# Conditional residual kernel: ScalarE's table load, its DMAs and the order of its work

## The chip, the cores and the metric

One core of one Trainium2 chip. The metric is the device time of one execution in microseconds; the kernel before has a median of 60.5 us over 3 runs (59.7 to 60.53).

## The reference

x is (8, 512, 256): 8 samples, 512 tokens, 256 channels. Two residual layers are applied to it, each with a weight that depends on the sample through cond (8 values a sample):

```
w_bot = einsum('bg,got->bot', cond, weight * mask)          # 8 experts, 256 x 256
x = x + einsum('bnt,bot->bno', x, w_bot) + bias
out  = einsum('btc,oc->bto', x, W_base) + b_base
h    = einsum('btc,erc->bter', x, As)                       # 8 experts of rank 16
lora = einsum('bter,eor,be->bto', h, Bs, cond)
x = x + out + lora * 2.0
```

All arrays are float32.

## The kernel before

Per sample b both layers are folded into one 256 x 256 matrix: W0(b) is the identity plus the mixed and masked weight of layer 0, W1(b) the identity plus W_base plus the LoRA product, and M(b) is their product. The output is M(b) applied to x(b), plus one bias for each sample. Exactness comes from splitting: each operand is written as hi + lo in the fp32r type, and `product` (L441) makes hi·hi, then hi·lo (the middle product), then lo·hi, with optional waits ahead of the second and the third.

**TensorE** (L439) runs 28 warm-up matmuls, `lora(0)`, `lora(1)`, `mixed(0..3)`, `lora(2)`, `mixed(4)`, `mixed(5)`, `lora(3)`, `mixed(6)`, `mixed(7)`, then the merges of samples 0 and 1 in halves with `lora(4)` between them, `apply(0)`, a small bias product, and for b = 1 to 7: `merge(b+1)`, `apply(b)`, `lora(b+4)`. `mixed(q)` (L473) mixes the eight experts for one eighth of W0's columns, for all samples; it needs `pack_in[q]`. `lora(b)` (L456) makes B times A scaled by cond. `merge(b)` (L498) makes M(b) in PSUM, and waits for W0_hi, W1_lo, the earlier M_lo, and ahead of its third products W0_lo. `apply(b)` (L506) multiplies M by x and waits for M_hi and x_lo, and ahead of its third products for M_lo.

**ScalarE** (L222) issues five input DMAs (factors B, `rest`, the base matrix, packs 3 and 5), makes A_hi for samples 0 to 5 (`a_hi`, L224), then W1_hi, W0_hi and x_hi pieces of the first samples. In the loop at L290, iteration b does in order m_hi(b+1), a_hi(b+5) where it is 6 or 7, x_hi(b+2), out0(b), w1_hi(b+3) where it is 4 or more, w0_hi(b+3). w0_hi(b) (L235) waits until GpSimd has added the identity to W0(b) (`eye_done`). out0 (L255) adds the bias to the first half of the output channels and writes it to SBUF; out0(0) waits for `bias_done`.

**VectorE** (L309) sets `warm`, splits B, makes A_lo for samples 0 to 4 (`a_lo`, L313), the masked W0 tiles (`w0`, L327) and W1 tiles (`w1`, L319) out of PSUM, then x_lo (L338) and M_lo (L346), three dot products for the bias, and bias_sb (L420). Its loop at L423 does, for b = 1 to 7, out1(b-1), a_lo(b+4), w1(b+3), x_lo(b+1), m_lo(b+1).

**GpSimd** (L171) adds the identity to the base matrix, makes W1_lo (`w1_lo`, L184) and W0_lo (`w0_lo`, L192), and `eye` (L198) adds the identity to W0. Its loop at L215 does w0_lo(b+2), eye(b+3), w1_lo(b+3). w1_lo(b) waits for w1_hi(b) of ScalarE, w0_lo(b) for w0_hi(b).

**SyncE** (L143) issues factors A, `head`, packs 1, 2, 4, 6, 7 and the x tiles with the bias rows behind the first, and then all stores.

Of the kernel before, what the change touches and what calls it, by code (L numbers as in the profile page):

```python
# [5 lines left out]
def conditional_residual_kernel(nc: bass.Bass, head: bass.AP, rest: bass.AP, packs: bass.AP, factors_A: bass.AP,  # L6
# [8 lines left out]
    ACT = mybir.ActivationFunctionType  # L15

    P = 128
    NB, _, XW = xT.shape
# [8 lines left out]
    NQ = C // TQ  # L27
    MIXW = P
    EXPW = KQ * C
    PACKW = EXPW + NT * TQ  # L30
    SCALING = 32.0 / 16
    EARLY = 6
    LEAD = 4
    XBUF = 4
    W1BUF = 4
# [4 lines left out]
    cut = MIXW + C  # L40

    with ExitStack() as ctx:
        def sb(name, shape, dt=f32):
            return ctx.enter_context(nc.sbuf_tensor(name, shape, dt))
# [8 lines left out]
        packs_sb = sb("packs_sb", [P, MIXW + NQ * PACKW])  # L53
# [18 lines left out]
        x_sb = sb("x_sb", [P, NB, NT, TOK])  # L72

        warm = sb("warm", [P, 128], bf16)
        ident = sb("ident", [P, P])
        row_products = sb("row_products", [P, C])
        A_bias0 = sb("A_bias0", [P, 1])
# [65 lines left out]
        @block.sync  # L143
        def _(sp):
            sp.dma_start(lora_sb[:, 0:OBT], factors_A).then_inc(lora_arrived, 16)
            sp.dma_start(packs_sb[:, 0:cut], head).then_inc(mix_in, 16)
            for q in (1, 2, 4, 6, 7):
                at = MIXW + q * PACKW
                sp.dma_start(packs_sb[:, at:at + PACKW], packs[q - 1]).then_inc(pack_in[q], 16)
            for b in range(NB):  # L150
                sp.dma_start(x_sb[:, b], xT[b].rearrange("p (j n) -> p j n", j=NT)).then_inc(x_in[b], 16)
                if b == 0:
                    sp.dma_start(rows_sb[:, :, :], rows.rearrange("p (j c) -> p j c", j=NT + 1)).then_inc(rows_in, 16)

            for b in range(NB):
                for j in range(NT):
                    if b < NB - 1 or j < NT - 1:
                        sp.wait_ge(out_done[j], b + 1)
                        sp.dma_start(outT[b, j], out_sb[:, b % 2, j, :]).then_inc(stored[b % 2][j], 16)

            sp.wait_ge(last_done, 1)
            sp.dma_start(outT[NB - 1, 1, :, 0:TOK // 2],
                         out_sb[:, 1, 1, 0:TOK // 2]).then_inc(stored[1][1], 16)
            sp.wait_ge(out_done[1], NB)
            sp.dma_start(outT[NB - 1, 1, :, TOK // 2:TOK],
                         out_sb[:, 1, 1, TOK // 2:TOK]).then_inc(stored[1][1], 16)
            for i in range(2):
                for j in range(NT):
                    sp.wait_ge(stored[i][j], 16 * (NB // 2 + (i == 1 and j == 1)))
# [52 lines left out]
        @block.scalar  # L222
        def _(act):
            def a_hi(b):  # L224
                nc.scalar.activation(A_hi[:, b], A_er, ACT.Copy,
                                     scale=cond_er[:, b:b + 1]).then_inc(ahi_done, 1)

            def w1_hi(b):
                act.wait_ge(w1_done, b + 1)

                if b >= W1BUF:
                    act.wait_ge(merge_mm, b - W1BUF + 1)
                nc.scalar.activation(W1_hi[:, b % W1BUF], W1[:, b % W1BUF], ACT.Copy).then_inc(w1hi_done, 1)  # L233

            def w0_hi(b):  # L235

                act.wait_ge(eye_done, b - 1)
                act.wait_ge(merge_mm, b - 1)
                nc.scalar.activation(W0_hi[:, b % 2], W0[:, b], ACT.Copy).then_inc(w0hi_done, 1)  # L239

            def m_hi(b):
                act.wait_ge(merge_mm, b + 1)

                if b >= 2:
                    act.wait_ge(apply_mm, 2 * (b - 1))
                nc.scalar.activation(M_hi[:, b % 2], ps_merge[b % 2][:, :, :], ACT.Copy).then_inc(mhi_done, 1)  # L246

            def split_x_hi(b):
                act.wait_ge(x_in[b], 16)

                if b >= XBUF:
                    act.wait_ge(apply_mm, 2 * (b - XBUF + 1))
                nc.scalar.activation(x_hi[:, b % XBUF], x_sb[:, b], ACT.Copy).then_inc(xhi_done, 1)  # L253

            def out0(b):  # L255
                act.wait_ge(apply_mm, 2 * b + 1)
                if b == 0:
                    act.wait_ge(bias_done, 1)

                if b >= 2:  # L260
                    act.wait_ge(stored[b % 2][0], 16 * (b // 2))
                nc.scalar.activation(out_sb[:, b % 2, 0, :], ps_out[b % 2 * NT][:, :], ACT.Identity,  # L262
                                     bias=bias_sb[:, 0, b:b + 1]).then_inc(out_done[0], 1)

            act.dma_start(lora_sb[:, OBT:OBT + C], factors_B).then_inc(B_arrived, 16)
            act.dma_start(packs_sb[:, cut:MIXW + PACKW], rest).then_inc(pack_in[0], 16)
            act.dma_start(base_sb[:, :, :], base.rearrange("p (j o) -> p j o", j=NT)).then_inc(base_in, 16)
            for q in (3, 5):
                at = MIXW + q * PACKW
                act.dma_start(packs_sb[:, at:at + PACKW], packs[q - 1]).then_inc(pack_in[q], 16)  # L270

            act.wait_ge(lora_arrived, 16)
            a_hi(0)
            for b in range(1, EARLY):
                a_hi(b)
            w1_hi(0)
            w1_hi(1)

            act.wait_ge(eye_first, 1)
            nc.scalar.activation(W0_hi[:, 0:2, :, 0:H], W0[:, 0:2, :, 0:H], ACT.Copy).then_inc(ramp_hi, 1)  # L280
            w1_hi(2)
            split_x_hi(0)
            for b in range(2):
                act.wait_ge(eye_second, 1)
                nc.scalar.activation(W0_hi[:, b, :, H:C], W0[:, b, :, H:C], ACT.Copy).then_inc(ramp_hi, 1)
            w1_hi(3)
            m_hi(0)
            split_x_hi(1)
            w0_hi(2)
            for b in range(NB):  # L290
                if b + 1 < NB:
                    m_hi(b + 1)
                if EARLY <= b + 5 < NB:
                    a_hi(b + 5)
                if b + 2 < NB:
                    split_x_hi(b + 2)
                out0(b)
                if 4 <= b + 3 < NB:
                    w1_hi(b + 3)
                if b + 3 < NB:  # L300
                    w0_hi(b + 3)

            b = NB - 1
            act.wait_ge(apply_mm, 2 * b + 2)
            act.wait_ge(stored[b % 2][1], 16 * (b // 2))
            nc.scalar.activation(out_sb[:, b % 2, 1, 0:TOK // 2], ps_out[b % 2 * NT + 1][:, 0:TOK // 2], ACT.Identity,
                                 bias=bias_sb[:, 1, b:b + 1]).then_inc(last_done, 1)

        @block.vector  # L309
        def _(dve):  # L310
            nc.vector.memset(warm[:, :], 0.0).then_inc(warm_set, 1)

            def a_lo(b):  # L313
                dve.wait_ge(ahi_done, b + 1)
                nc.vector.scalar_tensor_tensor(out=A_lo[:, b], in0=A_er, scalar=cond_er[:, b:b + 1],
                                               in1=A_hi[:, b].bitcast(f32),
                                               op0=ALU.mult, op1=ALU.subtract).then_inc(alo_done, 1)
# [56 lines left out]
            nc.vector.scalar_tensor_tensor(out=B_lo[:, :], in0=B_er, scalar=SCALING, in1=B_hi[:, :].bitcast(f32),  # L374
                                           op0=ALU.mult, op1=ALU.subtract).then_inc(blo_done, 1)
            dve.wait_ge(lora_arrived, 16)
            for b in range(LEAD + 1):
                a_lo(b)
            w0(0)
            w0(1)  # L380
# [41 lines left out]
            dve.wait_ge(bias_done, 1)  # L422
            for b in range(1, NB):  # L423
                out1(b - 1)
                if b + 4 < NB:
                    a_lo(b + 4)
                if b + 3 < NB:
                    w1(b + 3)
                if b + 1 < NB:
                    split_x_lo(b + 1)  # L430
                    m_lo(b + 1)
# [8 lines left out]
        def _(pe):  # L440
# [64 lines left out]

            def apply(b):  # L506
                pe.wait_ge(mhi_done, b + 1)
                pe.wait_ge(xlo_done, b + 1)
                m_lo_ready = (mlo_done, b + 1)
                for i in range(NT):  # L510

                    if b >= 2:
                        pe.wait_ge(out_done[i], b - 1)
                    cols = slice(i * P, (i + 1) * P)
                    whole = b < NB - 1 or i < NT - 1
                    for n in [slice(0, TOK)] if whole else [slice(0, TOK // 2), slice(TOK // 2, TOK)]:
                        bank = ps_out[b % 2 * NT + i][:, n] if n.start == 0 else ps_last
                        product(bank, [(M_hi[:, b % 2, j, cols], M_lo[:, b % 2, j, cols],
                                        x_hi[:, b % XBUF, j, n], x_lo[:, b % XBUF, j, n]) for j in range(NT)],
                                m_lo_ready).then_inc(apply_mm, 1)  # L520


            pe.wait_ge(warm_set, 1)
# [89 lines left out]
```

## Time and profile before

| | before |
|---|---|
| median of 3 runs | 60.5 us |
| the profiled execution | 59.7 us, its span 57.6 us |
| TensorE busy | 51.8 us (90%) |
| VectorE busy | 42.5 us (74%) |
| GpSimd busy | 31.9 us (55%) |
| ScalarE busy | 31.5 us (55%) |
| moved by DMA | 11.79 MB, 205 GB/s over the span |

The span is the part of the execution that the profile covers; 2.1 us of the measured time lie around it. Busy shares are averages over stages of different kinds: loading and mixing until about 16 us, the start of the merges until about 20, and from there eight applications of a merged matrix with the preparation of the next ones beside them. Matmuls are pipelined, and the ends that the profile gives them are modelled, so that two matmul rows may overlap.

### The profile page before, as it was taken

The page shows a single profiled execution, that of the slowest core. Times are in us where ns is not written, and L with a number is a line of the kernel's source. Part 1 is how long each engine was busy: PE and PEld are TensorE (multiplying, and loading weights), DVE is VectorE, ACT ScalarE, POOL GpSimd, SP SyncE. Part 2 cuts the span into 40 slices and gives each one's busy share as a digit, 9 for nine tenths or more (in the row PEclk, how much of TensorE's full clock was granted, in tenths as well). Part 3 has the DMA queues.
Part 4 walks back from the last instruction along what each step waited for, and adds up shares of the span by engine and source line. Part 5 has one row for each costly group of instructions (what it writes and reads, how often), then busy time and mean ns, then how long its engine had stood idle before and what let it go on. Part 6 is the DMA issues. An engine that isn't in the chain of part 4 may idle for free.

```text
span 57.6 us, 998 instructions
## 1 busy us (share of the span) xinstructions
PE 51.8 (90%) x342; PEld 46.6 (81%) x342; DVE 42.5 (74%) x65; ACT 31.5 (55%) x51; POOL 31.9 (55%) x30
## 2 busy tenths in 40 slices
PE   3984997999999899999889999999999999999910
PEld 3963996999999688988668799889889889888900
DVE  0036948859596996999999999999996987825030
ACT  0089700445906889001998994991894980440800
POOL 4000014499960059991299999999999992000000
PEclk9999999999999999999999999999999999999999
DMA  0799999999999993000090544144044504404472
GB/s 0 182 345 244 296 360 397 414 420 421 409 409 398 409 387 136 20 0 0 13 351 16 210 155 169 43 152 182 17 171 168 193 3 182 182 0 182 182 272 92
DMA packets 5476, 11.79 MB, mean 205 GB/s; under 512 B 608, under 2 KB 1376, under 8 KB 5472
## 3 DMA queue, kind: packets, MB, share of 16 engines
q1 hardware_dynamic: 4752, 10.59, 49.2%
q10 hardware_dynamic: 720, 1.15, 5.8%
q8 instruction: 2, 0.03, 0.2%
q14 instruction: 2, 0.02, 0.1%
HBM read 7.54 MB, written 4.19 MB: 204 GB/s over the span
## 4 chain that ended last, share of the span: by engine, by line
PE 54%; DMA 12%; POOL 11%; DVE 7%; issue 7%; SPq 2%; ACT 1%; POOLq 0%
DMA packs_sb<-packs_dram 12%; PE ps_out L445 9%; PE ps_out L449 9%; PE ps_out L453 9%; PE ps_out L487 8%; PE ps_merge L453 5%; POOL W_lo L195 5%; POOL W L199 4%; PE ps_merge L449 4%; PE ps_merge L445 4%; POOL W_lo L189 2%; PE ps_lora L453 2%; PE ps_lora L449 2%; PE ps_lora L445 2%; DVE x_lo L343 2%
## 5 line engine op out<-in xcount | busy, mean ns | idle before, releaser
L343 DVE TENSOR_TENSOR x_lo<-x_sb,x_hi 128x1024 fp32r<-128x1024 f32 x8 | 12.8, 1599 | 0.0
L195 POOL TENSOR_TENSOR W_lo<-W,W_hi 128x512 fp32r<-128x512 f32 x6 | 10.2, 1694 | 3.1 <-ACT W_hi L239 3.1
L189 POOL TENSOR_TENSOR W_lo<-W,W_hi 128x512 fp32r<-128x512 f32 x8 | 10.5, 1313 | 1.6 <-ACT W_hi L233 1.6
L199 POOL TENSOR_TENSOR W<-W,ident 128x256 f32<-128x256 f32 x6 | 8.3, 1390 | 3.4 <-DVE x_lo L343 3.4
L445 PE MATMUL ps_out<-x_hi,M_hi 128*128 128x512 f32 (+1 forms) x32 | 9.9, 390 | 0.3 <-DVE x_lo L343 0.3
L449 PE MATMUL ps_out<-x_lo,M_hi 128*128 128x512 f32 (+1 forms) x32 | 9.7, 384 | 0.0
L453 PE MATMUL ps_out<-x_hi,M_lo 128*128 128x512 f32 (+1 forms) x32 | 9.7, 383 | 0.0
L262 ACT ACTIVATE out_sb<-ps_out,bias_sb 128x512 f32<-128x512 f32 x8 | 5.5, 683 | 6.9 <-DVE bias_sb L420 4.1
L253 ACT ACTIVATE x_hi<-x_sb 128x1024 fp32r<-128x1024 f32 x8 | 8.4, 1051 | 0.0
L487 PE MATMUL ps_out<-packs_sb 128*128 128x128 f32 x64 | 8.0, 277 | 0.3 <-DMA packs_sb<-packs_dram 0.3
L487 PEld LDWEIGHTS ps_out<-packs_sb 128*128 128x128 f32 x64 | 7.5, 191 | 0.5 <-DMA packs_sb<-packs_dram 0.5
L233 ACT ACTIVATE W_hi<-W 128x512 fp32r<-128x512 f32 x8 | 5.0, 628 | 4.7 <-DVE W L324 4.7
L332 DVE TENSOR_TENSOR W<-ps_out,packs_sb 128x512 f32<-128x512 f32 x8 | 5.5, 688 | 2.5 <-PE ps_out L487 2.5
L358 DVE TENSOR_SCALAR out_sb<-ps_out,bias_sb 128x512 f32<-128x512 f32 x7 | 5.2, 745 | 2.6 <-PE ps_out L453 2.6
L449 PEld LDWEIGHTS ps_out<-x_lo,M_hi 128*128 128x128 f32 x32 | 5.9, 188 | 1.3
L453 PEld LDWEIGHTS ps_out<-x_hi,M_lo 128*128 128x128 f32 x32 | 5.9, 188 | 1.2
L453 PE MATMUL ps_merge<-W_hi,W_lo 128*128 128x256 f32 x32 | 6.5, 286 | 0.3 <-POOL W_lo L195 0.3
L445 PE MATMUL ps_merge<-W_hi 128*128 128x256 f32 x32 | 6.7, 291 | 0.0
L445 PEld LDWEIGHTS ps_out<-x_hi,M_hi 128*128 128x128 f32 x32 | 5.5, 189 | 1.3 <-issue 0.5
L449 PE MATMUL ps_merge<-W_lo,W_hi 128*128 128x256 f32 x32 | 6.4, 282 | 0.0
L246 ACT ACTIVATE M_hi<-ps_merge 128x512 fp32r<-128x512 f32 x8 | 4.7, 590 | 2.6 <-PE ps_merge L453 2.5
L350 DVE TENSOR_TENSOR M_lo<-ps_merge,M_hi 128x512 fp32r<-128x512 f32 x8 | 5.5, 682 | 0.8 <-ACT M_hi L246 0.8
(50 smaller groups left out, 78.1 us busy)
## 6 DMA issues: line engine op xcount, KB each, us to landing
x_sb<-xT_dram SPq DMA_DIRECT2D x8, 512.0 KB, 12.4
outT_dram<-out_sb SPq DMA_DIRECT2D x15, 256.0 KB, 2.0
packs_sb<-packs_dram SPq DMA_DIRECT2D x5, 288.0 KB, 8.1
packs_sb<-packs_dram ACTq DMA_DIRECT2D x2, 288.0 KB, 8.2
rows_sb<-rows_dram SPq DMA_DIRECT2D x1, 384.0 KB, 8.8
base_sb<-base_dram ACTq DMA_DIRECT2D x1, 256.0 KB, 6.7
outT_dram<-out_sb SPq DMA_DIRECT2D x2, 128.0 KB, 1.8
packs_sb<-head_dram SPq DMA_DIRECT2D x1, 192.0 KB, 3.3
```

The lines of the kernel that those rows point to most:

```text
L189: pool.tensor_tensor(W1_lo[:, b % W1BUF], W1[:, b % W1BUF], W1_hi[:, b % W1BUF].bitcast(f32), ALU.subtract).then_inc(w1lo_done, 1)
L195: pool.tensor_tensor(W0_lo[:, b % 2], W0[:, b], W0_hi[:, b % 2].bitcast(f32), ALU.subtract).then_inc(w0lo_done, 1)
L199: pool.tensor_tensor(diagonal(b), diagonal(b), ident[:, :].unsqueeze(1).to_broadcast([P, NT, P]), ALU.add).then_inc(eye_done, 1)
L253: nc.scalar.activation(x_hi[:, b % XBUF], x_sb[:, b], ACT.Copy).then_inc(xhi_done, 1)
L262: nc.scalar.activation(out_sb[:, b % 2, 0, :], ps_out[b % 2 * NT][:, :], ACT.Identity, bias=bias_sb[:, 0, b:b + 1]).then_inc(out_done[0], 1)
L332: nc.vector.tensor_tensor(W0[:, :, :, ts].rearrange("p b j t -> p j b t"), ps_mix[q % 4][:, :].rearrange("p (j b t) -> p j b t", j=NT, t=T ...
L343: nc.vector.tensor_tensor(x_lo[:, b % XBUF], x_sb[:, b], x_hi[:, b % XBUF].bitcast(f32), ALU.subtract).then_inc(xlo_done, 1)
L350: nc.vector.tensor_tensor(M_lo[:, b % 2], ps_merge[b % 2][:, :, :], M_hi[:, b % 2].bitcast(f32), ALU.subtract).then_inc(mlo_done, 1)
L445: nc.tensor.matmul(out, hi_l, hi_r, start=(n == 0), stop=False)
L449: nc.tensor.matmul(out, hi_l, lo_r, start=False, stop=False)
L453: mm = nc.tensor.matmul(out, lo_l, hi_r, start=False, stop=(n == len(terms) - 1))
L487: mm = nc.tensor.matmul(dst[:, j, :, k, :], pack(q)[0][:, k, j * P:(j + 1) * P], mix, start=True, stop=True)
```

## The change

In words: a ScalarE activation on one column of `warm` is put behind the first DMA issue, so that the function table is loaded there; `rest` and packs 3 and 5 are issued by SyncE in the order of their use; ScalarE issues factors B and the base matrix alone. All eight A_hi and A_lo are made up front, none in the loops. In ScalarE's loop w0_hi(b+3) comes ahead of out0(b) and w1_hi(b+3). `apply` waits for x_hi at its start and for x_lo ahead of its middle products; both lo waits stand in the first half of the output channels only.

```diff
@@ sync
-            for q in (1, 2, 4, 6, 7):
+            sp.dma_start(packs_sb[:, cut:MIXW + PACKW], rest).then_inc(pack_in[0], 16)
+            for q in range(1, NQ):
                 at = MIXW + q * PACKW
                 sp.dma_start(packs_sb[:, at:at + PACKW], packs[q - 1]).then_inc(pack_in[q], 16)
@@ scalar
             act.dma_start(lora_sb[:, OBT:OBT + C], factors_B).then_inc(B_arrived, 16)
-            act.dma_start(packs_sb[:, cut:MIXW + PACKW], rest).then_inc(pack_in[0], 16)
+
+            act.wait_ge(warm_set, 1)
+            nc.scalar.activation(table_sb[:, :], warm[:, 0:1], ACT.Copy)
             act.dma_start(base_sb[:, :, :], base.rearrange("p (j o) -> p j o", j=NT)).then_inc(base_in, 16)
-            for q in (3, 5):
-                at = MIXW + q * PACKW
-                act.dma_start(packs_sb[:, at:at + PACKW], packs[q - 1]).then_inc(pack_in[q], 16)
 
             act.wait_ge(lora_arrived, 16)
-            a_hi(0)
-            for b in range(1, EARLY):
+            for b in range(NB):
                 a_hi(b)
...
             for b in range(NB):
                 if b + 1 < NB:
                     m_hi(b + 1)
-                if EARLY <= b + 5 < NB:
-                    a_hi(b + 5)
                 if b + 2 < NB:
                     split_x_hi(b + 2)
+                if b + 3 < NB:
+                    w0_hi(b + 3)
                 out0(b)
                 if 4 <= b + 3 < NB:
                     w1_hi(b + 3)
-                if b + 3 < NB:
-                    w0_hi(b + 3)
@@ vector
-            for b in range(LEAD + 1):
+            for b in range(NB):
                 a_lo(b)
...
                 out1(b - 1)
-                if b + 4 < NB:
-                    a_lo(b + 4)
                 if b + 3 < NB:
                     w1(b + 3)
@@ tensor
                 pe.wait_ge(mhi_done, b + 1)
-                pe.wait_ge(xlo_done, b + 1)
+                pe.wait_ge(xhi_done, b + 1)
                 m_lo_ready = (mlo_done, b + 1)
...
-                                m_lo_ready).then_inc(apply_mm, 1)
+                                m_lo_ready if i == 0 else None,
+                                (xlo_done, b + 1) if i == 0 else None).then_inc(apply_mm, 1)
```

## Rows read from the trace of the kernel before

**Rows 1.** Chain that ended last: start us, duration us, what.
```profile
29.83 0.51 PE ps_merge L453 x2
...
31.05 0.61 PE ps_out L445 x2
...
36.11 0.47 PE ps_out L445 x2
...
45.19 0.47 PE ps_out L445 x2
...
49.37 0.47 PE ps_out L445 x2
```

**Rows 2.** Windows: stretch, its length, busy of each engine, PE clock, DMA share, GB/s.
```profile
28.00:43.60 15.60, 15.08 (x90) 13.20 (x89) 15.20 (x18) 13.23 (x22) 15.12 (x10) 1.00 0.36 137
43.60:55.00 11.40, 11.31 (x67) 9.89 (x65) 6.97 (x8) 5.30 (x9) 4.35 (x4) 1.00 0.37 138
```

**Rows 3.** GpSimd's timeline: start us, us, line, operation, out<-in, idle before and releaser.
```profile
28.48 1.30 POOL L195 TENSOR_TENSOR W_lo<-W,W_hi 128x512 fp32r<-128x512 f32 x1 [2.34 <-ACT W_hi L239]
...
34.12 1.72 POOL L199 TENSOR_TENSOR W<-W,ident 128x256 f32<-128x256 f32 x1
...
43.73 0.73 POOL L199 TENSOR_TENSOR W<-W,ident 128x256 f32<-128x256 f32 x1
44.42 1.28 POOL L189 TENSOR_TENSOR W_lo<-W,W_hi 128x512 fp32r<-128x512 f32 x1
```

**Rows 4.** Waits: who waited for whom, us in total, times, longest us.
```profile
ACT W_hi L239 <- POOL W L199: 3.2, 5, 1.2
```

**Rows 5.** ScalarE's timeline, its start and the loop around 30 us.
```profile
3.10 1.28 ACT L225 ACT_TABLE_LOAD   x1 [3.10 <-issue]
4.39 2.51 ACT L225 ACTIVATE A_hi<-lora_sb 128x256 fp32r<-128x256 f32 x6
...
27.20 0.69 ACT L262 ACTIVATE out_sb<-ps_out,bias_sb 128x512 f32<-128x512 f32 x1 [4.11 <-DVE bias_sb L420]
...
28.30 0.59 ACT L246 ACTIVATE M_hi<-ps_merge 128x512 fp32r<-128x512 f32 x1
...
29.18 1.06 ACT L253 ACTIVATE x_hi<-x_sb 128x1024 fp32r<-128x1024 f32 x1
30.12 0.69 ACT L262 ACTIVATE out_sb<-ps_out,bias_sb 128x512 f32<-128x512 f32 x1
30.70 0.64 ACT L233 ACTIVATE W_hi<-W 128x512 fp32r<-128x512 f32 x1
31.49 0.63 ACT L239 ACTIVATE W_hi<-W 128x512 fp32r<-128x512 f32 x1 [0.16 <-POOL W L199]
```

**Rows 6.** DMA issues: transfer, queue, KB, us from issue to landing.
```profile
base_sb<-base_dram ACTq DMA_DIRECT2D x1, 256.0 KB, 6.7
...
lora_sb<-factors_A_dram SPq DMA_DIRECT2D x1, 134.0 KB, 2.8
```

**Rows 7.** VectorE's timeline, its start and the loop around 34 us.
```profile
4.07 0.42 DVE L374 SCALAR_TENSOR_TENSOR B_lo<-lora_sb,B_hi 128x256 fp32r<-128x256 f32 x1
5.03 2.07 DVE L315 SCALAR_TENSOR_TENSOR A_lo<-lora_sb,A_hi 128x256 fp32r<-128x256 f32 x5 [0.53 <-ACT A_hi L225]
...
33.52 1.72 DVE L343 TENSOR_TENSOR x_lo<-x_sb,x_hi 128x1024 fp32r<-128x1024 f32 x1
...
35.76 0.74 DVE L358 TENSOR_SCALAR out_sb<-ps_out,bias_sb 128x512 f32<-128x512 f32 x1
```

**Rows 8.** TensorE's timeline: mixing steps 0 and 1, 2 and 3, and the first apply.
```profile
6.86 2.01 PE L487 MATMUL ps_out<-packs_sb 128*128 128x128 f32 x16
9.20 2.05 PE L487 MATMUL ps_out<-packs_sb 128*128 128x128 f32 x16 [0.32 <-DMA packs_sb<-packs_dram]
...
20.26 0.70 PE L445 MATMUL ps_out<-x_hi,M_hi 128*128 128x512 f32 x2 [0.33 <-DVE x_lo L343]
```

**Rows 9.** Line 343, x_lo: durations in ns, minimum, median and maximum.
```profile
L343 DVE TENSOR_TENSOR x_lo<-x_sb,x_hi x8: 1206/1524/2329, 18.9 to 48.6; 128x1024 fp32r<-128x1024 f32 x8
```

More of the change, by code:

```diff
@@ L31, in conditional_residual_kernel @@
     SCALING = 32.0 / 16
-    EARLY = 6
     LEAD = 4
@@ L74, in conditional_residual_kernel @@
         warm = sb("warm", [P, 128], bf16)
+        table_sb = sb("table_sb", [P, 1])
         ident = sb("ident", [P, P])
```

## The prediction

> **What bounds the kernel now.** I read the chain of waits first [rows 1]. From 29.83 us to the last matmul every piece of it is TensorE, one product behind the other; 45.19 to 49.37 is one iteration without a LoRA product, 4.18 us, and 31.05 to 36.11 one with it, 5.06. The windows agree: TensorE is idle for 0.52 us of 28.0 to 43.6 and 0.09 of 43.6 to 55.0, at a granted clock of 1.00 [rows 2]. So an edit behind 30 us gains nothing unless TensorE starts that stretch earlier, and costs nothing until some other engine's cycle is longer than 4.2 to 5.1 us. The engine nearest to that is GpSimd: its three operations of an iteration follow one another without a gap there, 34.12 and 43.73 being the same operation (the identity added to W0, `eye`) at 1.72 and 0.73 us [rows 3]. The waits name one more link: ScalarE's `w0_hi` waited five times for `eye`, 3.2 us in all [rows 4].
>
> **Front.** ScalarE loads its table from 3.10 to 4.38 and only then makes the six A_hi, 0.42 us each [rows 5]. Factors A had landed 2.8 us after an issue at 0.74, at about 3.55 [rows 6]. With the table loaded behind `warm` (the load 1.28 us, plus one activation on a single column, not in this trace: between nothing and the 0.42 of an A_hi, I take 0.2) it is over near 2.7, ahead of the factors. A_hi(0) is then ready near 4.0. A_lo(0) can start when B_lo ends, 4.49, instead of 5.03 [rows 7]: 0.54 less, and LoRA products 0 and 1, which end at 6.86 now, end at 6.32. TensorE then meets its second limit, the pack for which it waited 0.32 us before 9.20 [rows 8]. Its transfer shared the engines with packs 3 and 5 on ScalarE's queue. With all packs in one order, one pack less (288 KB) is ahead of it. The base transfer is issued 1.3 to 1.5 us later than at 1.65 and landed 6.7 us after its issue [rows 6]; now few bytes are before it on its queue, so I take a landing between 6.5 and 8.5, before the first W1 needs it. The two mixing steps that open at 9.20 then open between 8.35 (all of 0.54 + 0.32) and 9.2 (nothing gained, if the last of the 16 engines is as late as now, or if `rest`, now third on SyncE's queue, is late). I take a shift of 0.6, bounds 0 and 0.85.
>
> The three extra A_lo at the front cost VectorE 3 x 0.41 = 1.2 us [rows 7], but they start 0.54 earlier. They end near 7.85; the first mixed tile is ready near 7.4 (one of the two mixing steps of 2.01 us behind 6.32), so its product with the mask starts up to 0.45 late. TensorE needs that tile only for mixing step 4, near 12 [rows 8], which covers it; without that cover it would cost the 0.45. ScalarE's two extra A_hi end near 7.0, under the same cover. The A pieces that leave the loop were 0.4 to 0.5 us of each engine in three iterations; there TensorE is the bound, so by themselves they bring nothing.
>
> **Middle products.** apply(0) waited 0.33 us for x_lo(0) [rows 8]. It now needs only x_hi and M_hi, and its hi·hi pair covers the rest of x_lo: 0.33 gained once. Nowhere else in the stretch is that wait the last. Dropping the repeated wait of the second half is worth nothing.
>
> **The order on ScalarE.** Now an iteration runs m_hi(b+1), x_hi(b+2), out0(b), w1_hi(b+3), w0_hi(b+3); at 30.12, 30.70 and 31.49 the last three stand, and w0_hi idles 0.16 us for `eye` [rows 5]. The change puts w0_hi first. At b = 0 that helps: w0_hi(3) no longer stands behind the output that waited 4.11 us for the bias. But for b = 1 to 4 w1_hi(b+3) is now behind w0_hi(b+3), which needs GpSimd's eye(b+3), and GpSimd's next operation is w1_lo(b+3), which needs w1_hi(b+3). Before, w1_hi was done while GpSimd worked, and GpSimd went on at once. The new loop is serial: w0_lo, eye, then ScalarE's w0_hi, out0, w1_hi, then w1_lo, w0_lo. ScalarE's part is 0.53 + 0.58 + 0.64 = 1.75 us (neighbours start 0.1 less than a duration apart), with 0.11 for the two handovers. GpSimd's part is 0.70 + 1.26 + 1.27 = 3.23 from its undisturbed forms [rows 3]. Period: 5.1 us, against the 4.18 to 5.06 of TensorE.
>
> Where it starts: out0(0) goes at 27.20 now, behind the bias; 0.6 earlier is 26.6. Behind it are m_hi(2), 0.48, and x_hi(3), 0.95, as in the present order [rows 5]. That puts w0_hi(4) at 26.6 + 0.58 + 0.48 + 0.95 = 28.6, w1_hi(4) done at 30.35, w1_lo(4) done at 31.65 and w0_lo(4) at 32.95. Three periods on, w0_lo(7) ends at 48.25. From the end of a w0_lo to the start of the apply behind it TensorE took 1.26 us (29.79 to 31.05) [rows 1, 3]. apply(6) would start at 49.5, against 49.37 now: the early gains (0.6 + 0.33 and the early w0_hi(3)) are all given back, and the sum is +0.1 if nothing collides.
>
> **Collisions.** x_lo takes 1.21 us at best, 1.52 in the middle and 2.33 at worst [rows 9]. The x_lo that began at 33.52 ended at 35.2, and the eye that began at 34.12 took 1.72 instead of 0.73: one engine stood until the other was through, and an eye behind an x_lo loses about 1.0 to 1.1 us [rows 3, 7]. VectorE's operations that read PSUM keep 0.74 at all times. The Trainium skill (SBUF — State Buffer, section Who interferes with whom) states that VectorE with two SBUF inputs and GpSimd reading SBUF take an exclusive lock for the whole instruction. If they shared bandwidth instead, an overlap of 0.4 us would cost 0.4 and not 1.1, and the sum would be about +0.9; the 1.72 us row speaks for the lock.
>
> Where does x_lo fall in the new loop? x_lo(3) follows m_lo(2), out1(1) and w1(5) and is ready near 30.8, inside w1_lo(4) (30.4 to 31.65): it goes first at 31.65, and w0_lo(4) is pushed 1.1 back. x_lo(4) and x_lo(5) are ready close behind an eye, at 34.7 and 39.4, and run in GpSimd's idle 1.86 us, free; the second misses eye(6) by 0.3 only. x_lo(6) waits for apply(4), is ready at 43.8 inside w0_lo(6), and pushes eye(7). Two collisions: 2 x 1.1 = 2.2. apply(6) then starts near 51.7, +2.3. Behind it the kernel is unchanged. Bounds: 0 to 4 collisions, +0.1 to +4.5, to which the front adds -0.25 to +0.6.
>
> **Sum.** The profiled execution took 59.7 us (span 57.6), so +2.3 gives 62.0; against the median of the runs, 60.5, it gives 62.8. I take 62.5.
>
> **Rivals.** (a) Loop as worked out, with two or more collisions: 61.9 to 64.5, chance 0.64. (b) Loop serial, but x_lo collides once or never, since it hangs on differences of 0.3 us: 59.8 to 61.7, chance 0.23. For it: the idle stretch is longer than an x_lo. (c) The other side: GpSimd doesn't wait for w1_hi, because ScalarE finds every `eye` already done. Then TensorE stays dense, and the gain is 0.6 + 0.33 + 0.52 of present idle [rows 2] = 1.45, or 58.3 to 59.1. It decides if each eye ends before x_hi on ScalarE does. At b = 1 it does; for b = 2 it would have to end by 32 while w0_lo(4) alone ends at 32.95. Chance 0.08. (d) TensorE's clock falls in the new gaps of 1 to 2 us per iteration. All stretches were at 1.00 [rows 2], including those with short waits. One iteration at 1.2 GHz instead of 2.4 would need 8.4 us for its 4.18, at least 2.2 over the period: 64.7 and up. Chance 0.05.
> The Trainium skill (TensorE: Matmul & The Clock Gate, section HAM oscillation — how this bites in real kernels) tells that idle gaps between groups of matmuls can put the clock back again and again; no stretch of this trace has gaps of that size, so it speaks for (d) without showing it.
>
> **How the numbers follow.** About 2% can be told from no change here, 1.2 us: faster is below 59.3, slower above 61.7. (c) gives faster, (b) same, (a) and (d) slower, but the thin edge of (a) falls within 2%: 0.08, 0.24, 0.68. The range cuts (c), the lower part of (b) and (d): 60.2 to 64.4. The likeliest case alone is 61.9 to 64.4.
>
> **What would show it.** GpSimd idle about 1.9 us ahead of each w1_lo from the fourth on, released by ScalarE's W1_hi; ScalarE idle at w0_hi for more than 1 us per iteration, released by eye; TensorE waiting for W1_lo and W0_lo in merges 5, 6, 7; one or more x_lo beside a GpSimd operation of over 1.7 us. On the front: A_lo starting near 4.5, mixing near 8.5. If TensorE is dense behind 30 us, the order was harmless and (c) holds; if the first apply is not earlier than 20.26, the front gave nothing.

## The result and the profile after

The changed kernel takes 62.79 us (median of 12 executions, 62.54 to 63.31); the kernel before, beside it, 60.22. The ratio is 1.056, 95% interval 1.051 to 1.062: slower, and every execution of the changed kernel is longer than every one of the kernel before (58.90 to 60.89). Many executions of the kernel before are about 1.5 us longer than its others, and the ratio compares with the shorter ones (58.90 to 59.73 here); the last experiment is about this difference.

| | before | after |
|---|---|---|
| span of the profiled execution | 57.6 us | 60.7 us |
| TensorE busy | 51.8 us (90%) | 52.8 us (87%) |
| GpSimd busy | 31.9 us (55%) | 29.2 us (48%) |
| VectorE busy | 42.5 us (74%) | 42.5 us (70%) |
| ScalarE busy | 31.5 us (55%) | 31.4 us (52%) |

The work is the same: TensorE has 342 matmuls in both, VectorE 65 instructions, and ScalarE has one more, the activation on `warm` (0.20 us). What is new is a wait that runs through the loop. The windows of the kernel after (columns as in [rows 2]):

```profile
28.00:43.60 15.60, 14.62 (x89) 12.81 (x88) 12.90 (x16) 10.80 (x18) 8.43 (x7) 1.00 0.33 120
43.60:58.00 14.40, 12.55 (x69) 10.10 (x67) 6.84 (x8) 6.56 (x11) 5.74 (x5) 1.00 0.34 127
```

GpSimd, which was busy for 15.12 of 15.60 us in the first of these stretches [rows 2], is busy for 8.43. TensorE, dense before, is idle for 0.98 and 1.85 us. The waits of the kernel after, longest in total first:

```profile
POOL W_lo L190 <- ACT W_hi L234: 13.9, 5, 4.3
ACT W_hi L240 <- POOL W L200: 9.6, 5, 2.9
DVE M_lo L347 <- ACT M_hi L247: 6.7, 5, 2.9
```

The two ends of the loop wait for each other: `w1_lo` on GpSimd for `w1_hi` on ScalarE (13.9 us, of which 4.0 are in the front, 4.32 are the start of the loop and three times 1.84 its rounds), `w0_hi` on ScalarE for `eye` on GpSimd (9.6, was 3.2 [rows 4]). GpSimd's timeline shows each round (beside [rows 3]):

```profile
25.02 1.47 POOL L196 TENSOR_TENSOR W_lo<-W,W_hi 128x512 fp32r<-128x512 f32 x1
26.46 0.71 POOL L200 TENSOR_TENSOR W<-W,ident 128x256 f32<-128x256 f32 x1
31.49 1.30 POOL L190 TENSOR_TENSOR W_lo<-W,W_hi 128x512 fp32r<-128x512 f32 x1 [4.32 <-ACT W_hi L234]
32.76 2.25 POOL L196 TENSOR_TENSOR W_lo<-W,W_hi 128x512 fp32r<-128x512 f32 x1
34.97 0.73 POOL L200 TENSOR_TENSOR W<-W,ident 128x256 f32<-128x256 f32 x1
37.54 1.29 POOL L190 TENSOR_TENSOR W_lo<-W,W_hi 128x512 fp32r<-128x512 f32 x1 [1.84 <-ACT W_hi L234]
...
40.04 0.73 POOL L200 TENSOR_TENSOR W<-W,ident 128x256 f32<-128x256 f32 x1
42.62 1.30 POOL L190 TENSOR_TENSOR W_lo<-W,W_hi 128x512 fp32r<-128x512 f32 x1 [1.84 <-ACT W_hi L234]
...
45.11 1.71 POOL L200 TENSOR_TENSOR W<-W,ident 128x256 f32<-128x256 f32 x1
48.66 1.28 POOL L190 TENSOR_TENSOR W_lo<-W,W_hi 128x512 fp32r<-128x512 f32 x1 [1.84 <-ACT W_hi L234]
```

After each eye from 34.97 on it stands still for 1.84 us (the 4.32 us before that end with the bias, for which ScalarE stood), and w1_lo starts at 31.49, 37.54, 42.62 and 48.66: periods of 6.05, 5.08 and 6.04 us. On ScalarE the start and one round look like this (beside [rows 5]):

```profile
1.16 1.28 ACT L269 ACT_TABLE_LOAD   x1 [1.16 <-PEq L601]
1.22 0.40 ACTq L270 DMA_DIRECT2D base_sb<-base_dram  x1
2.46 0.20 ACT L269 ACTIVATE table_sb<-warm 128x1 f32<-128x1 bf16 x1
3.47 3.31 ACT L226 ACTIVATE A_hi<-lora_sb 128x256 fp32r<-128x256 f32 x8 [0.81 <-DMA lora_sb<-factors_A_dram]
...
35.73 0.63 ACT L240 ACTIVATE W_hi<-W 128x512 fp32r<-128x512 f32 x1 [2.88 <-POOL W L200]
36.27 0.67 ACT L263 ACTIVATE out_sb<-ps_out,bias_sb 128x512 f32<-128x512 f32 x1
36.84 0.62 ACT L234 ACTIVATE W_hi<-W 128x512 fp32r<-128x512 f32 x1
```

VectorE, beside [rows 7]:

```profile
4.32 3.66 DVE L312 SCALAR_TENSOR_TENSOR A_lo<-lora_sb,A_hi 128x256 fp32r<-128x256 f32 x8
...
25.28 1.23 DVE L409 TENSOR_TENSOR bias_sum<-lora_sb 128x2 f32<-128x2 f32 x1
26.55 0.65 DVE L412 TENSOR_TENSOR fixed_bias<-bias_sum,base_bias 128x2 f32<-128x2 f32 x1
...
31.88 2.00 DVE L340 TENSOR_TENSOR x_lo<-x_sb,x_hi 128x1024 fp32r<-128x1024 f32 x1
...
35.66 1.21 DVE L340 TENSOR_TENSOR x_lo<-x_sb,x_hi 128x1024 fp32r<-128x1024 f32 x1
...
44.81 1.42 DVE L340 TENSOR_TENSOR x_lo<-x_sb,x_hi 128x1024 fp32r<-128x1024 f32 x1
```

The two small additions for the bias, `bias_sum` and `fixed_bias`, were far shorter in the kernel before:

```profile
26.36 0.15 DVE L412 TENSOR_TENSOR bias_sum<-lora_sb 128x2 f32<-128x2 f32 x1
26.55 0.16 DVE L415 TENSOR_TENSOR fixed_bias<-bias_sum,base_bias 128x2 f32<-128x2 f32 x1
```

TensorE, beside [rows 8], with the two longest of its five waits behind 20 us:

```profile
6.15 3.73 PE L482 MATMUL ps_out<-packs_sb 128*128 128x128 f32 x32
...
27.73 0.36 PE L440 MATMUL ps_lora<-B_hi,A_hi 128*128 128x256 f32 x1 [1.27 <-DVE bias_sb L417]
...
35.06 0.50 PE L448 MATMUL ps_merge<-W_hi,W_lo 128*128 128x256 f32 x2 [0.98 <-POOL W_lo L196]
```

And the end of the loop in the chain of waits, beside [rows 1]:

```profile
48.66 1.28 POOL W_lo L190
...
51.23 0.50 PE ps_merge L448 x2
...
52.45 0.47 PE ps_out L440 x2
```

apply(6) starts at 52.45 instead of 49.37: 3.08 us later, which is the whole difference of the spans (60.7 - 57.6 = 3.1). It stood 1.1 us ahead at the first eye (19.17 instead of 20.27), so 4.2 us were lost in between: 1.6 us ahead of the bias (1.23 + 0.65 instead of 0.15 + 0.16 us) and, by subtraction, 2.6 in the rounds. The runs below take each of the two away by itself.

### The profile page after: what moved, and what is told of

The parts are those of the page before. It is cut to its first block, busy times and chain, and to the rows that moved or that the text cites. A ratio compares the mean times of both kernels' runs of the same rounds, so it can differ in the third digit from the quotient of the medians.

```text
span 60.7 us, 999 instructions
## 1 busy us (share of the span) xinstructions
PE 52.8 (87%) x342; PEld 46.3 (76%) x342; DVE 42.5 (70%) x65; ACT 31.4 (52%) x52; POOL 29.2 (48%) x30
## 4 chain that ended last, share of the span: by engine, by line
PE 33%; POOL 26%; issue 26%; DVE 7%; POOLq 2%; ACT 1%
POOL W_lo L196 12%; PE ps_out L482 10%; POOL W L200 10%; PE ps_merge L521 5%; POOL W_lo L190 4%; PE ps_lora L440 3%; PE ps_out L440 3%; PE ps_out L444 3%; PE ps_out L448 3%; PE ps_lora L448 2%; PE ps_lora L444 2%; POOLq L41 2%; DVE x_lo L340 2%; DVE W_lo L365 1%; PE ps_merge L448 1%
## 5 line engine op out<-in xcount | busy, mean ns | idle before, releaser
L190 POOL TENSOR_TENSOR W_lo<-W,W_hi 128x512 fp32r<-128x512 f32 x8 | 10.5, 1316 | 13.9 <-ACT W_hi L234 13.9
L340 DVE TENSOR_TENSOR x_lo<-x_sb,x_hi 128x1024 fp32r<-128x1024 f32 x8 | 11.8, 1469 | 0.0
L196 POOL TENSOR_TENSOR W_lo<-W,W_hi 128x512 fp32r<-128x512 f32 x6 | 8.8, 1474 | 0.7 <-ACT W_hi L240 0.7
L240 ACT ACTIVATE W_hi<-W 128x512 fp32r<-128x512 f32 x6 | 3.8, 632 | 9.6 <-POOL W L200 9.6
L200 POOL TENSOR_TENSOR W<-W,ident 128x256 f32<-128x256 f32 x6 | 6.4, 1061 | 2.9 <-DVE x_lo L340 2.9
L448 PEld LDWEIGHTS ps_merge<-W_hi,W_lo 128*128 128x128 f32 x32 | 4.9, 191 | 2.7 <-POOL W_lo L196 2.5
L234 ACT ACTIVATE W_hi<-W 128x512 fp32r<-128x512 f32 x8 | 5.0, 625 | 3.6 <-DVE W L321 3.6
```

Of the source, the lines that this page charges most:

```text
L190: pool.tensor_tensor(W1_lo[:, b % W1BUF], W1[:, b % W1BUF], W1_hi[:, b % W1BUF].bitcast(f32), ALU.subtract).then_inc(w1lo_done, 1)
L196: pool.tensor_tensor(W0_lo[:, b % 2], W0[:, b], W0_hi[:, b % 2].bitcast(f32), ALU.subtract).then_inc(w0lo_done, 1)
L200: pool.tensor_tensor(diagonal(b), diagonal(b), ident[:, :].unsqueeze(1).to_broadcast([P, NT, P]), ALU.add).then_inc(eye_done, 1)
L340: nc.vector.tensor_tensor(x_lo[:, b % XBUF], x_sb[:, b], x_hi[:, b % XBUF].bitcast(f32), ALU.subtract).then_inc(xlo_done, 1)
L448: mm = nc.tensor.matmul(out, lo_l, hi_r, start=False, stop=(n == len(terms) - 1))
```

## The experiments

Theory A: the round between GpSimd and ScalarE, closed by w1_hi standing behind w0_hi, costs the time. Theory B: the other parts of the change do. Theory C: what costs is the late out0. The first four runs are to set them apart. Each run has the kernel before beside it; its median was 60.58 us beside these four.

### The old order in the changed kernel

```diff
+                out0(b)
+                if 4 <= b + 3 < NB:
+                    w1_hi(b + 3)
                 if b + 3 < NB:
                     w0_hi(b + 3)
-                out0(b)
-                if 4 <= b + 3 < NB:
-                    w1_hi(b + 3)
```

> The changed kernel with ScalarE's loop put back to out0, w1_hi, w0_hi; all else of the change kept. Theory A (the serial loop between GpSimd's eye and ScalarE's w1_hi costs the time): GpSimd no longer idles ahead of w1_lo in the loop, periods fall from 5.07 to 6.04 us back to 4.2 to 4.9, and the 1.1 us that the front gained stay; with the first apply's 0.33 the kernel takes 58.5 to 59.2. Theory B (the cost comes from the other parts: packs in one queue, more splits up front): it stays near 62.8, at least above 61.

Measured: 59.46 us, a ratio of 0.999, interval 0.994 to 1.004; six executions took 59.09 to 59.52 and four 61.25 to 61.36. The 3.3 us of loss go, so theory B falls. They are both losses of the new order: in this run w0_hi(3) stands behind out0(0) again, and the two bias additions are back at 0.15 and 0.16 us. But the median lies 0.3 above the range expected, so the gain of the front did not arrive at the end. TensorE's timeline of the profiled execution, one of the four long ones, names why:

```profile
30.05 0.66 PE L448 MATMUL ps_merge<-W_hi,W_lo 128*128 128x256 f32 x2 [1.61 <-POOL W_lo L196]
30.51 0.63 PE L440 MATMUL ps_merge<-W_hi 128*128 128x256 f32 x2
```

It waited 1.61 us for w0_lo(3), and behind that the same pair of merge matmuls that takes 0.40 us elsewhere took 0.63: the clock had fallen to its lower level, a granted clock of 0.50 from 30.5 to 33.5 us. Over wider windows the same run reads:

```profile
32.00:34.00 2.00, 2.00 (x6) 1.56 (x6) 0.69 (x1) 1.55 (x2) 2.00 (x2) 0.59 0.00 0
34.00:36.00 2.00, 2.00 (x13) 1.73 (x12) 0.40 (x1) 1.73 (x3) 1.42 (x3) 1.00 0.13 47
```

The fall comes on top of the wait, and the ten executions show both cases: a mean clock of 0.97 in the four long ones, 1.00 in the others. Where the 1.61 us come from is seen below, in the run with the splits alone.

### The new order in the kernel before

```diff
+                if b + 3 < NB:
+                    w0_hi(b + 3)
                 out0(b)
                 if 4 <= b + 3 < NB:
                     w1_hi(b + 3)
-                if b + 3 < NB:
-                    w0_hi(b + 3)
```

> The kernel before with only the loop order w0_hi, out0, w1_hi. Theory A: the same serial loop without the 1.1 us of the front, so 62.8 + 1.1 = 63.9, and GpSimd idles 1.8 us ahead of each w1_lo from the fourth on. Theory B: within 0.6 us of the kernel before, 60.2.

Measured: 63.96 us, ratio 1.078 (1.057 to 1.099). The order alone makes the kernel before slower than the whole change does, by about the front that is missing. GpSimd waited 1.84 us ahead of w1_lo in each of the last three rounds, the first of them here:

```profile
38.51 1.35 POOL L189 TENSOR_TENSOR W_lo<-W,W_hi 128x512 fp32r<-128x512 f32 x1 [1.84 <-ACT W_hi L233]
```

The new order costs the time in both directions, put in or taken out. These two runs don't separate the round from the bias: here the two additions took 1.24 and 0.65 us. The next run does.

### w1_hi, w0_hi, out0

```diff
+                if 4 <= b + 3 < NB:
+                    w1_hi(b + 3)
                 if b + 3 < NB:
                     w0_hi(b + 3)
                 out0(b)
-                if 4 <= b + 3 < NB:
-                    w1_hi(b + 3)
```

> The changed kernel with the loop order w1_hi, w0_hi, out0. Theory A: w1_hi no longer stands behind an eye, so GpSimd goes from eye to w1_lo at once; the LoRA product that waits for the bias stays at about 27.7, and behind it TensorE is dense: 59.0 to 59.8. Theory C (what costs is the late out0, which holds its PSUM bank and its store back, not w1_hi): out0 is still behind eye and now later, so the time stays above 61.5.

Measured: 58.72 us, a ratio of 0.988 (0.981 to 0.996). out0 is later than in any other order, and the kernel is faster: theory C falls. The bias additions still take 1.23 and 0.65 us, so the 4.1 us that come out here are the round's alone. From the second round on GpSimd goes from eye to w1_lo without a gap:

```profile
33.58 1.72 POOL L200 TENSOR_TENSOR W<-W,ident 128x256 f32<-128x256 f32 x1
35.26 1.30 POOL L190 TENSOR_TENSOR W_lo<-W,W_hi 128x512 fp32r<-128x512 f32 x1
```

The measured time is 0.3 below the range that was expected. TensorE's one wait behind the front was again 1.27 us for the bias, and theory A holds.

### out0, w0_hi, w1_hi

```diff
+                out0(b)
                 if b + 3 < NB:
                     w0_hi(b + 3)
-                out0(b)
                 if 4 <= b + 3 < NB:
                     w1_hi(b + 3)
```

> The changed kernel with the loop order out0, w0_hi, w1_hi. Theory A: still serial, since w1_hi is behind eye, but 0.58 us shorter per iteration (periods 4.5 to 5.5 instead of 5.07 to 6.04), so about 1.2 to 2.3 us less than 62.8: 60.5 to 61.6. Theory C: out0 is early again, so all of the loss goes: below 59.8.

Measured: 59.76 us, ratio 1.002 (0.996 to 1.008); theory A wanted 60.5 to 61.6. The round is shorter as it said: w1_lo starts at 32.59, 37.09, 41.61 and 46.52, periods of 4.50, 4.52 and 4.91, GpSimd idle for 1.26 us in each. I had left out two things. TensorE needs 4.9 us in the rounds with a LoRA product, so a period of 4.5 is no bound there. And with out0(0) ahead of w0_hi(3) the bias additions take 0.15 and 0.16 us, so the second loss goes too. By itself this run doesn't part A from C; the one before does.

### The bias without its small additions

```diff
+            nc.vector.tensor_tensor(bias_sum[:, :], bias0, bias1, ALU.add).then_inc(fixed_done, 1)
             for b in range(NB):
                 a_lo(b)
...
-            nc.vector.tensor_tensor(bias_sum[:, :], bias0, bias1, ALU.add).then_inc(fixed_done, 1)
             dve.wait_ge(fixed_done, 1)
             dve.wait_ge(dots_done, 1 + NT)
-            nc.vector.tensor_tensor(fixed_bias[:, :], bias_sum[:, :], base_bias0[:, :], ALU.add).then_inc(fixed_done, 1)
-            dve.wait_ge(fixed_done, 2)
...
-                last = nc.vector.tensor_scalar(bias_sb[:, j, :], ps_bias[:, j, :], fixed_bias[:, j:j + 1], None, ALU.add)
+                last = nc.vector.tensor_scalar(bias_sb[:, j, :], ps_bias[:, j, :], bias_sum[:, j:j + 1],
+                                               base_bias0[:, j:j + 1], ALU.add, ALU.add)
```

> The changed kernel, its ScalarE order kept, with the two small bias additions taken out of VectorE's queue behind the dot products: bias_sum is made up front, and the second addition is folded into the operation that reads the bias product from PSUM. In the changed kernel they took 1.23 and 0.65 us instead of 0.15 and 0.16, standing beside GpSimd's w0_lo(3) and eye(4), and the serial loop starts when the bias is there. Theory A with that collision: bias_sb is ready near 25.7 instead of 27.6, TensorE's 1.27 us wait for it goes, w0_hi(4) starts 1.9 earlier, and the kernel takes 60.9 to 61.5. Rival (the bias does not set the start of the loop, GpSimd's own queue does): within 0.4 of 62.8.

Measured: 61.14 us (60.89 to 61.31), 1.65 less than the changed kernel. The bias pair starts behind the last dot product, and not 1.9 us after it:

```profile
25.91 0.48 DVE L415 TENSOR_SCALAR bias_sb<-ps_lora,bias_sum,base_bias 128x8 f32<-128x8 f32 x2
```

So two additions on 2 columns each cost 1.6 us, because w0_hi(3), moved ahead of out0(0), had brought w0_lo(3) and the eye behind it beside them: bias_sum ran from 25.28 to 26.51 and w0_lo(3) to 26.49, fixed_bias from 26.55 to 27.20 and the eye to 27.17. This is the second loss of the change, and it comes from the same move.

### Both repairs together

The edits of the last run and the order w1_hi, w0_hi, out0.

> The changed kernel with the bias additions moved as in the run beside it and the loop order w1_hi, w0_hi, out0. Theory A: both losses are gone, TensorE is dense from the first mixing step on: 58.7 less the 1.27 us wait for the bias, 57.2 to 57.8. Rival (GpSimd, which had no gap in the loop with that order, is the next bound): 58.2 to 58.7.

Measured: 57.22 us (57.03 to 57.52; before 60.60 beside it, 58.77 at its lowest). TensorE has no wait from the first LoRA product to the last product:

```profile
28.00:43.60 15.60, 15.60 (x98) 14.04 (x98) 14.12 (x16) 12.27 (x20) 14.22 (x11) 1.00 0.37 137
```

It is the fastest version of this study, and from the front on only TensorE's own work bounds it. It was measured in 4 executions, so its distance to before, 1.5 us from the lowest of those and 3.4 from their median, has no interval.

### x_lo behind m_lo

```diff
                 if b + 1 < NB:
-                    split_x_lo(b + 1)
                     m_lo(b + 1)
+                    split_x_lo(b + 1)
```

> The changed kernel with VectorE's loop making m_lo(b+1) before x_lo(b+1). m_lo waits for m_hi, which ScalarE makes right behind w1_hi, so x_lo becomes ready while GpSimd is in w1_lo or w0_lo, in every iteration. Theory (each such meeting costs GpSimd one x_lo, 1.0 us, and the serial loop passes it on): the two periods of 5.07 become 6.0, the time 64.3 to 65.0. Rival (TensorE or the waits for M_hi hide it): within 0.5 of 62.8.

Measured: 64.60 us (64.47 to 64.68), 1.8 more than the changed kernel. No instruction was added. All four w0_lo of the loop now take 2.24 to 2.26 us, where three of them took 1.28; two of them in GpSimd's timeline:

```profile
44.95 2.25 POOL L196 TENSOR_TENSOR W_lo<-W,W_hi 128x512 fp32r<-128x512 f32 x1
...
50.98 2.24 POOL L196 TENSOR_TENSOR W_lo<-W,W_hi 128x512 fp32r<-128x512 f32 x1
```

A meeting costs GpSimd 0.97 us; the loop has four of them, where the changed kernel has two, so 1.94 us more are expected and 1.8 came.

### The parts of the front alone

The sizes of this section are read from one trace each, and the front differs from execution to execution: the first eye lies between 19.16 and 20.14 us in the seven profiled kernels that have the whole new front, and at 19.62 in the kernel before with the new order, against 20.27 in the kernel before.

The early table load alone (the activation on `warm` put into the kernel before):

> The kernel before with only the early table load (the activation on one column of warm behind the first DMA issue). A_lo(0) starts near 4.4 instead of 5.03 and the first LoRA products end 0.55 earlier, but TensorE then waits for packs: theory F (packs are the second limit of the front) says at most 0.3 us come out, 59.9 to 60.3, with pack waits of 0.6 to 0.9 in TensorE. Rival (packs are no limit): the whole 0.55, and no more pack wait than the 0.32 of before.

Measured: 59.23 us (58.46 to 60.06; before 60.65). TensorE:

```profile
8.91 2.05 PE L491 MATMUL ps_out<-packs_sb 128*128 128x128 f32 x16 [0.29 <-DMA packs_sb<-packs_dram]
```

The packs are the second limit: the mixing steps that opened at 9.20 [rows 8] open at 8.91, 0.29 us come out, and the first eye moves from 20.27 to 19.98. The time lies 0.7 below the range expected, which had started from a median with the longer executions in it. The size of the pack wait was missed too: the pack was 0.29 earlier this time, and the LoRA products ended only 0.3 earlier (mixing from 6.55 instead of 6.86), as the twelve of them took 2.37 us instead of 1.91, the first ones further apart.

The moved DMAs alone (`rest` and packs 3 and 5 to SyncE's queue):

> The kernel before with only the DMAs moved: rest and packs 3 and 5 on SyncE's queue in the order of use, the table load still ahead of the first A_hi. Theory F: the pack wait of 0.32 goes, LoRA products still end at 6.86: 59.8 to 60.1, and the times of single executions lie closer together than those of before. Rival (two queues bring the packs sooner): slower by 0.3 or more, with a pack wait over 0.5.

Measured: 58.47 us (58.07 to 58.70). That is a clear miss, on the good side. ScalarE's and GpSimd's timelines:

```profile
1.65 1.28 ACT L226 ACT_TABLE_LOAD   x1 [1.65 <-PEq L602]
3.39 2.50 ACT L226 ACTIVATE A_hi<-lora_sb 128x256 fp32r<-128x256 f32 x6 [0.46 <-DMA lora_sb<-factors_A_dram]
```

```profile
19.07 0.73 POOL L200 TENSOR_TENSOR W<-W,ident 128x256 f32<-128x256 f32 x1 [3.00 <-DVE x_lo L340]
```

With three DMA issues less in front of it, the table load moves to 1.65 by itself: before, it began at 3.10 only because five issues stood ahead of it. In these two traces this one edit holds the whole gain of the front (first eye at 19.07, the changed kernel's at 19.16), and the activation on `warm` adds nothing to it.

All A_hi and A_lo up front, alone:

> The kernel before with only all A_hi and A_lo made up front. TensorE's wait for A_lo in LoRA product 5 (0.24, with the weight load 0.44) goes; the three extra A_lo delay VectorE's first mixed tile by 1.2 us to about 9.2, which is covered up to TensorE's mixing step 4. Expected 59.7 to 60.3; if the delay is not covered, up to 61.0.

Measured: 61.33 us (60.01 to 63.18, 4 executions that lie too far apart for a size). TensorE and GpSimd in the profiled one:

```profile
31.16 0.50 PE L448 MATMUL ps_merge<-W_hi,W_lo 128*128 128x256 f32 x2 [1.61 <-POOL W_lo L195]
```

```profile
28.84 2.27 POOL L195 TENSOR_TENSOR W_lo<-W,W_hi 128x512 fp32r<-128x512 f32 x1 [2.33 <-ACT W_hi L239]
```

The same wait of 1.61 us as in the run with the old order. Without A_lo(5) in VectorE's queue, x_lo(2) starts at 28.76, just ahead of w0_lo(3) at 28.84, and w0_lo(3) takes 2.27 us instead of 1.30 [rows 3]. The A_lo had kept them apart. From the first eye to apply(2) it is 20.61 to 32.38, 11.77 us, against 10.78 before. So with the old order this part of the change costs 1.0 us in the middle, about as much as the front gains; neither of my two expectations named it. The range up to 61.0 did not hold either.

The waits of `apply` alone:

> The kernel before with only apply's waits changed (x_hi at the start, x_lo ahead of the middle products, both lo waits in the first half only). The 0.33 us ahead of the first apply goes, nothing else changes: 59.7 to 60.2. If the next limit is GpSimd's w0_lo(3), which waits for the bias and not for TensorE, nothing comes out at the end: within 0.1 of before.

Measured: 60.97 us (60.92 to 61.74; before 60.65), above the range expected. All four executions are long ones; the profiled one is 1.5 us later at the first eye, which the next run looks into, so the reading is made from there: eye(2) to apply(2) is 21.78 to 32.57, 10.79 us, against 20.27 to 31.05, 10.78, in the kernel before. Nothing comes out: w0_lo(3) waits for the bias through out0(0), and not for TensorE.

### The gap ahead of the first LoRA product

In the trace of the run with the waits alone the first LoRA products and mixing steps are slow. TensorE's timeline:

```profile
5.34 0.41 PE L449 MATMUL ps_lora<-B_lo,A_hi 128*128 128x256 f32 x1
...
7.87 4.89 PE L487 MATMUL ps_out<-packs_sb 128*128 128x128 f32 x32
```

Four mixing steps took 4.89 us in one row, where the changed kernel needed 3.73; LoRA products follow one another at 0.21 us instead of 0.12. I read that as the clock's lower level, and it is an inference: the profile's granted clock reads 1.00 in this stretch, in this run as in all others. What speaks for it is that matmuls of the same shape, 128x256, stood 0.21 to 0.22 us apart in the run with the old order where the granted clock was 0.50. In the kernel before TensorE stands idle from the last warm-up matmul (4.12) to the first LoRA product:

```profile
4.95 0.39 PE L445 MATMUL ps_lora<-B_hi,A_hi 128*128 128x256 f32 x1 [0.84 <-ACT A_hi L225]
```

The edit was to close that gap:

```diff
-    WARM = 28
+    WARM = 36
```

> The kernel before with 36 warm-up matmuls instead of 28, 0.11 us each, so that TensorE has no gap between the last of them (4.12) and the first LoRA product (4.95). In traces where that gap is there, a LoRA product takes either 0.12 us from the start (the clock's higher level) or 0.21 us until 7.9 and later, and the executions of before lie in two groups, near 59.1 and near 60.7. Theory G (the gap before the first LoRA product decides whether the clock rises in time): all executions lie in one group, median 59.0 to 59.5. Rival (the groups come from the packs or something else): two groups as before, median 60.2 to 60.7.

Measured: 59.46 us over 12 executions, 58.91 to 59.93. Of the 17 executions of the kernel before beside it 12 took 60.29 to 61.52, with spans of 58.2 to 59.2 us, and five took 58.92 to 60.02, with spans of 57.0 to 57.3; the median of all is 60.59. The twelve spans of this run are 57.1 to 58.1, and its ratio to the shorter executions is 1.000 (0.992 to 1.009). Its mixing starts as that of the kernel before did in the profiled execution, one of the shorter ones:

```profile
4.95 0.39 PE L445 MATMUL ps_lora<-B_hi,A_hi 128*128 128x256 f32 x1 [0.26 <-ACT A_hi L225]
5.18 0.28 PE L449 MATMUL ps_lora<-B_lo,A_hi 128*128 128x256 f32 x1
...
6.85 2.11 PE L487 MATMUL ps_out<-packs_sb 128*128 128x128 f32 x16
```

The long executions are gone, but the gap is not: the eight more matmuls took 0.58 us instead of the 0.9 expected, and 0.26 us of the 0.84 are left. The edit also makes the warm-up longer, so this run alone doesn't tell the gap from the length. For the gap speaks the changed kernel: it has 28 warm-up matmuls, its first LoRA product follows them at 4.09 without a wait, and its 12 executions lie within 0.8 us. In the profiled executions of the kernels with the early A_hi the products were 0.12 us apart from between 5.1 and 7.0 us on, in the run with the waits alone still 0.21 at 7.65. So a gap behind the warm-up costs about 1.5 us in more than half of the executions of the kernel before, most likely by a late rise of the clock. Why an execution with the gap goes the one or the other way stays open.

## Why the prediction was right, and where not

62.5 was predicted, 62.79 measured, by the case that was named the likeliest: the closed round with two collisions. That the figure came so close is in part luck. The forecast was a shift of +2.3 us, and its base leaned on the median of 60.5, which has the longer executions in it; the measured shift was 3.1 us between the profiled spans and 3.3 by the ratio of 1.056. The base was too high by about as much as the shift was too small.

**The round.** Predicted 5.1 us without a collision, 1.86 of it idle on GpSimd; measured 5.08 and 1.84. The order w1_hi, w0_hi, out0, which opens the round and leaves all else, takes 4.1 us away; the new order alone, put into the kernel before, gives a ratio of 1.078.

**The collisions.** Predicted: x_lo(3) pushes w0_lo(4), x_lo(4) and x_lo(5) are free, x_lo(6) pushes eye(7). The rows: w0_lo(4) 2.25 us, w1_lo and w0_lo of rounds 5 and 6 undisturbed, eye(7) 1.71. The price was 0.97 to 1.0, not 1.1. The experiment that makes x_lo meet w0_lo in every round confirms place and price. By the lock of the Trainium skill (SBUF — State Buffer, section Who interferes with whom) the later operation stands until the earlier one is through. The trace agrees: bias_sum, 0.15 us by itself, began at 25.28 and ended at 26.51, just behind w0_lo(3), which ended at 26.49. With a bandwidth shared by halves it would have taken about 0.3 us, by my estimate from the 0.15.

**The front.** Predicted a shift of 0.6 with bounds 0 and 0.85; 1.1 measured in the profiled execution. The term that came out otherwise there is the pack wait. I let it limit the mixing at 8.35 to 9.2; four steps ran from 6.15 without a wait. The packs landed 5.5 us after their issue in the median, instead of 8.1. But that is one execution. Over the seven traces with the new front the first eye lies 0.1 to 1.1 us ahead of the 20.27 of before, 0.65 in the mean; the run with w1_hi first still waited 0.26 us for `rest` and 0.15 for a pack, the one with out0 first 0.36 for a pack, and the kernel before with only the new order waited for none. So the 0.6 may well be the typical gain, and the runs don't show that it was mis-sized. I also had the base transfer issued at 3.0; it was issued at 1.22, during the table load.

**The start of the loop.** Predicted w0_hi(4) at 28.6, measured 29.70. The step that failed is "out0(0) goes at 27.20 now, behind the bias; 0.6 earlier is 26.6": the shift was carried through the bias, though I had noted that w0_hi(3), and with it w0_lo(3), now comes ahead of it, and knew the price of a meeting. I had looked for collisions of x_lo only. Two operations of 0.15 and 0.16 us became 1.23 and 0.65. In the profiled execution the two differences, 0.5 more gained in front and 1.6 more lost here, leave +1.1, and with the cheaper collisions the end was 0.75 later than predicted (52.45 against 51.7).

**At no cost or gain.** Of the A pieces that leave the loop the prediction says "by themselves they bring nothing". That was wrong: taken out of the kernel before they cost about 1 us, since an A_lo was what kept x_lo(2) off w0_lo(3). The "0.33 gained once" of the middle products was worth nothing at the end in the kernel before, since w0_lo(3) hung on the bias.

**The clock.** Rival (d), a clock that falls in the gaps of the loop, did not occur in the changed kernel, with waits up to 1.27 us. It did occur in the run with the old order, after a wait of 1.61, at a cost of about 2 us. The Trainium skill (TensorE: Matmul & The Clock Gate, section HAM oscillation — how this bites in real kernels) speaks of gaps that put the clock back. Here waits of up to 1.45 us left it up (the run with x_lo behind m_lo), and a wait of 1.61 was followed by a fall in some executions.

## What to carry to other kernels

When a wait is moved ahead of other work on an in-order engine, ask of each instruction that is now behind it who needs it: here the engine that was waited for itself needed w1_hi next, and two engines that had overlapped took turns. Put first what the other engine needs first (w1_hi, then w0_hi, then the output), and recheck every small operation that now runs beside new neighbours: two additions on two columns cost 1.6 us, more than the whole front gained. In this kernel ScalarE's function table was loaded behind the DMA issues that stood in front of its first activation (at 3.10 behind five, at 1.65 behind two), so moving those issues to another queue was enough to have it early. And where the start differs from execution to execution, a single trace doesn't give the size of a gain of 1 us there; several do.

## What the runs showed of the hardware that was not expected

- ScalarE's DMA issue at 1.22 ran during its table load (1.16 to 2.44): an issue behind the load and its activation did not wait for either.
- A VectorE addition of two columns took 1.23 us instead of 0.15 beside GpSimd's w0_lo; what it paid is the rest of its neighbour, which ended at 26.49, and not its own length.
- With a gap of 0.8 us on TensorE behind its warm-up matmuls, 12 of 17 executions were about 1.5 us longer; with 0.26 us of the gap left, none of 12. In the one long execution with such a gap that was profiled, of the kernel with the waits alone, LoRA products stood 0.21 us apart up to 7.65, instead of 0.12.
- The granted clock of the profile read 1.00 in that stretch too; only the spacing of the matmuls shows it as slow.
- The first eye of kernels with the same front lay between 19.16 and 20.14 us.
- Three kernels have a wait of 1.61 us in mid-kernel (the old order, out0 first, the splits alone). In 8 of their 25 executions the mean granted clock is 0.97 instead of 1.00; the one of them that was profiled shows the fall right behind that wait, and those of the old-order kernel took about 2 us more (61.3 against 59.2).
